# A graph layer on one core: a block cut with a short column, six node chunks ahead of the edges, and another share of row transfers for SyncE

## The chip, the cores and the metric

The kernel runs on one core of a Trainium2 chip. A core has TensorE (PE), VectorE (DVE), ScalarE (ACT), GpSimd (POOL) and SyncE (SP), each with its own instruction queue; SP, ACT and POOL can issue DMAs. The metric is the device time of one execution in microseconds (us), as the median of several runs; lower is better.

## The reference

There are N = 100000 nodes of F = 32 floats and E = 25000 edges sorted by their target `dst`, each with `edge_attr` of 2 heads x 32. Cut to what matters:

```
h  = relu(layernorm(x))
en = (h @ W2s + b2s)[src]; ev = (h @ W2d + b2d)[dst]      # per edge, 2 heads x 32
e  = sum(leaky_relu(en + ev) * attn)                        # one score per edge and head
alpha = softmax of e over the edges with the same dst
msg = softmax(en * edge_attr * alpha) over the 32 features
out = x + (h + segment_sum(msg over dst), heads summed) @ W1 + b1
```

So every node has a dense part (`x + h @ W1 + b1`), and the nodes that are a `dst` of some edge get the sum of messages on top.

## The kernel before, in words

**Nodes.** The 100000 nodes stand on 125 partitions and are done in M = 13 chunks of about 1 MB: load, layernorm on DVE (L1155 to L1166) with a square and a square root on ACT, transposes and products on PE, four additions on DVE (L1174), and a store to `out`. The buffers `xm` are three (`XB`), so chunk m + 3 is loaded after the store of chunk m.

**Edges.** The edges stand on 128 partitions in 196 columns, in two blocks: columns 0 to 63 and 64 to 195. For each column the 128 rows of `x` named by `src` and the 128 named by `dst` must be fetched into `ends`. POOL does this with one indirect DMA per column and side (L568), as the first thing it does and without waiting for a result. SP fetches the `src` side of the last SINGLE = 8 columns instead, one DMA of 128 bytes per row (L539), after it loaded the address of each row into a register.

The edges are then worked in 13 groups g of 16 columns (the last two have 12 and 8). The outer loop of DVE, ACT and PE runs over g. One pass of it holds the layernorm and products of edge group g, node chunk m = MBEFORE + g as long as there is one, and for g = 4 to 11 also the last stage (`third`) of one of eight parts of block 0. MBEFORE chunks are done before the loop, one after the other. The softmax of block 0 lies between g = 3 and g = 4, and that of block 1 behind the loop; then come the eleven parts of block 1 with 12 columns each. `third` ends with the final rows of its columns in `base` (L1375), counted by the semaphore `s_row`.

**Stores.** A row of an edge goes to `out` only if it is the last one of its target in the partition; the other rows get the address NOWHERE, and their DMA is skipped. Since these rows replace what the node chunks stored, nobody may store one before all 13 chunks have been stored. POOL stores one column per indirect DMA (L634) once its gathers are issued. Columns 0 to 5 (STORED = 6) are stored by SP row by row (L553), and columns 6 to 8 (ASTORED = 3) by ACT (L791). SP's order is: loads, the fetches, then this wait, then the stores:

```
            sp.wait_ge(s_row, 1)
            sp.wait_ge(s_row_idx, 16)
            for b in range(XB):
                sp.wait_ge(s_store[b], 32 * len(range(b, M, XB)))
```

The last node chunk is stored by ACT at the start of the pass behind the one that worked on it: `if m == M: node_store(m - 1)` with m = MBEFORE + g.

**Padding.** 25000 edges don't fill 128 x 196 places. Before, the last partition of block 1 has 44 real columns and is filled up from the first edges.

Of the kernel before, what the change touches and what calls it, by code (L numbers as in the profile page):

```python
# [5 lines left out]
def gnn_kernel(nc, x, src, dst, edge_attr, W1, b1, W2s, b2s, W2d, b2d, attn, out):  # L6
    fp32, bf16, i32 = mybir.dt.float32, mybir.dt.bfloat16, mybir.dt.int32
    ALU, ACT, AX = mybir.AluOpType, mybir.ActivationFunctionType, mybir.AxisListType
    ds = bass.ds
# [11 lines left out]

    EP = 128
# [7 lines left out]
    LASTROW = E - EDGE0[1] - (EP - 1) * CB  # L30
    PADS = CB - LASTROW
# [3 lines left out]
    SINGLE = 8  # L35
# [3 lines left out]
    STORED = 6  # L39
# [6 lines left out]
    assert C % G == 0 and CA % G == 0 and 0 < LASTROW <= CB and EARLY <= G  # L46
# [64 lines left out]
    MBEFORE = 2  # L111
# [10 lines left out]
    r_e = edge_attr.rearrange("e h f -> e (h f)")  # L122

    ctx = ExitStack()
    with ctx:
# [45 lines left out]

        single_idx = sb("single_idx", [1, EP * SINGLE], i32)

        src_far = sb("src_far", [EP, SINGLE], i32)
        scat_far = sb("scat_far", [EP, POOL0], i32)
# [30 lines left out]
        store_idx = sqm[0:1].rearrange("p n f -> p (n f)")[:, 0:EP * POOL0].bitcast(i32)  # L206
# [107 lines left out]
        src_single = nc.dram_tensor("src_single", [EP * SINGLE, 1], i32, kind="Internal").ap()  # L314
        scat_rows = nc.dram_tensor("scat_rows", [EP * POOL0, 1], i32, kind="Internal").ap()
# [20 lines left out]
        s_far = sem("s_far")  # L336
        s_scat_far = sem("s_scat_far")
# [114 lines left out]
        def rows_full(k):  # L452
            return ((0, EP, CA),) if k == 0 else ((0, EA, CB), (EA, EP - 1, CB), (EP - 1, EP, LASTROW))

        def gathered(g):
            c0, n = GROUPS[g]
            early = EARLY if g == 0 else 0
            single = SINGLE if g == NG - 1 else 0
            return 16 * (2 * (n - early) - single)

        IDX_DMAS = (1, 3 + (PADS > 0))

        def load_indices(engine, k, tile, of, done):
            c0 = COL0[k]
            for p0, p1, n in rows_full(k):
                e0 = EDGE0[k] + p0 * COLS[k]
                engine.dma_start(tile[p0:p1, c0:c0 + n],
                                 of[e0:e0 + (p1 - p0 - 1) * COLS[k] + n].rearrange("(p c) -> p c", c=n)).then_inc(done[k], 16)
            if k == 1 and PADS:
                engine.dma_start(tile[EP - 1:EP, C - PADS:C], of[0:PADS].rearrange("(p c) -> p c", p=1)).then_inc(done[k], 16)  # L470

        EXT_DMAS = 6
# [24 lines left out]
        def _(sp):  # L497
            load_indices(sp, 0, dst_idx, dst, s_dst)

            sp.wait_ge(s_pads, 1)  # L500
            one_row = lambda a, b: dst[a:b].rearrange("(p c) -> p c", p=1)
            sp.dma_start(dst_ext[0:1, 1:CA + 2], one_row(0, CA + 1)).then_inc(s_ext, 16)
            for k, p0, p1 in ((0, 1, EA + 1), (0, EA + 1, EP), (1, 0, EA), (1, EA, EP - 1)):
                n = COLS[k]
                sp.dma_start(dst_ext[p0:p1, EXT0[k]:EXT0[k] + n + 2],
                             bass.AP(tensor=dst.tensor, offset=dst.offset + EDGE0[k] + p0 * n - 1, ap=[[n, p1 - p0], [1, n + 2]])
                             ).then_inc(s_ext, 16)
            sp.dma_start(dst_ext[EP - 1:EP, EXT0[1]:EXT0[1] + LASTROW + 1], one_row(E - LASTROW - 1, E)).then_inc(s_ext, 16)
# [3 lines left out]
            def load_attr(k):  # L512
                for p0, p1, n in rows_full(k):
                    e0 = EDGE0[k] + p0 * COLS[k]
                    sp.dma_start(er[p0:p1, COL0[k]:COL0[k] + n, :],
                                 r_e[e0:e0 + (p1 - p0 - 1) * COLS[k] + n, :].rearrange("(p c) j -> p c j", c=n)
                                 ).then_inc(s_attr[k], 16)
                if k == 1 and PADS:
                    sp.dma_start(er[EP - 1:EP, C - PADS:C, :], r_e[0:PADS, :].rearrange("(p c) j -> p c j", p=1)
                                 ).then_inc(s_attr[1], 16)  # L520
# [4 lines left out]
            load_indices(sp, 1, dst_idx, dst, s_dst)  # L525
            load_attr(0)
            for m in range(1, XB):
                move(sp, m, True)
            load_attr(1)

            sp.wait_ge(s_single_idx, 32)
            for e0 in range(0, EP * SINGLE, AT_ONCE):
                e1 = min(e0 + AT_ONCE, EP * SINGLE)
                _, nodes = nc.values_load_multi_w_load_instructions(
                    single_idx[0:1, e0:e1], engines=[mybir.EngineType.SP], min_val=0, max_val=(N - 1) * ROW_BYTES,
                    skip_runtime_bounds_check_because="src has nodes of x")
# [18 lines left out]
            sp.wait_ge(s_single_scat, 16 * EP * STORED)  # L555

        @block.gpsimd
        def _(pool):
# [22 lines left out]
            with pool.If(flag != 0):  # L581
# [19 lines left out]
                for k in (0, 1):  # L601
                    rows_of = lambda v: v[EDGE0[k]:EDGE0[k] + EP * COLS[k], :].rearrange("(p c) w -> p (c w)", p=EP)
                    nc.gpsimd.dma_start(src_idx[:, block_cols(k)], rows_of(src_sorted)).then_inc(s_reload, 16)
                    nc.gpsimd.dma_start(flat(er[:, block_cols(k), :]), rows_of(attr_sorted)).then_inc(s_reload, 16)
                one = lambda a, b: dst_sorted[a:b, :].rearrange("(p c) w -> p (c w)", p=1)
                nc.gpsimd.dma_start(dst_ext[0:1, 1:CA + 2], one(0, CA + 1)).then_inc(s_reload, 16)
                for k, p0 in ((0, 1), (1, 0)):
                    n = COLS[k]
                    nc.gpsimd.dma_start(dst_ext[p0:p0 + EP - 1, EXT0[k]:EXT0[k] + n + 2],
                                        bass.AP(tensor=dst_sorted.tensor, offset=dst_sorted.offset + EDGE0[k] + p0 * n - 1,  # L610
                                                ap=[[n, EP - 1], [1, n + 2]])).then_inc(s_reload, 16)
                nc.gpsimd.dma_start(dst_ext[EP - 1:EP, EXT0[1]:EXT0[1] + CB + 1], one(EP * C - CB - 1, EP * C)).then_inc(s_reload, 16)
# [31 lines left out]
            for t, (c0, n) in enumerate(GROUPS3):  # L644
# [15 lines left out]
        def _(act):  # L660
            load_indices(act, 0, src_idx, src, s_src)
            load_indices(act, 1, src_idx, src, s_src)
# [12 lines left out]
            act.wait_ge(s_far, 1)  # L675
            act.dma_start(src_single.rearrange("(p c) w -> p (c w)", c=SINGLE), src_far[:]).then_inc(s_single_idx, 16)
            act.wait_ge(s_single_idx, 16)
            act.dma_start(single_idx[0:1, 0:EP * SINGLE], src_single.rearrange("(a p) w -> a (p w)", a=1)).then_inc(s_single_idx, 16)
# [116 lines left out]
            for g, (c0, n) in enumerate(GROUPS):  # L795
# [205 lines left out]
        def _(dve):  # L1001
# [3 lines left out]
            V.memset(dst_ext[96:EP, EXT0[1] + LASTROW:C + 4], NOWHERE).then_inc(s_pads, 1)  # L1005
# [24 lines left out]
            with dve.If(flag != 0):  # L1030
                for k in (0, 1):
                    dve.wait_ge(s_attr[k], 16 * IDX_DMAS[k])
                dve.wait_ge(s_border, 16)
                dve.wait_ge(s_iota, 3)
# [8 lines left out]
                        lambda: V.tensor_scalar(smaller, own_dst, float(N), None, ALU.is_ge),  # L1043
                        lambda: V.scalar_tensor_tensor(place, own_no, -float(E), smaller, ALU.add, ALU.mult))
# [25 lines left out]
                dve.wait_ge(s_reload, 16 * 9)  # L1070
# [13 lines left out]
            V.tensor_scalar(src_far[:], src_idx[:, SINGLE0:C], float(ROW_BYTES), None, ALU.mult).then_inc(s_far, 1)  # L1084
# [5 lines left out]
            real, keep, moved = reset[:], reset_head[:], reset_tail[:]  # L1090
# [93 lines left out]
            def edge_norm(g):  # L1184
# [11 lines left out]
                dve.wait_ge(s_gather[g], gathered(g))  # L1196
                if g == NG - 1:
# [45 lines left out]
            def softmax(k):  # L1243
# [7 lines left out]
                if k:  # L1251

# [242 lines left out]
```

## Time and profile before

| | us |
|---|---|
| median of 3 runs | 729.79 (729.54 to 730.4) |
| the profiled execution | 730.42 |
| its span | 728.8 |
| POOL busy | 549.7 (75%) |
| DVE busy | 494.7 (68%) |
| PE busy | 309.8 (43%) |
| ACT busy | 182.6 (25%) |

The span is the time from the first to the last event in the trace. Instructions that only issue a DMA on SP or ACT are not counted as busy there; in the rows they stand under SPq and ACTq.

### The profile page before, as it was taken

The page shows a single profiled execution, that of the slowest core. Times are in us where ns is not written, and L with a number is a line of the kernel's source. Part 1 is how long each engine was busy: PE and PEld are TensorE (multiplying, and loading weights), DVE is VectorE, ACT ScalarE, POOL GpSimd, SP SyncE. Part 2 cuts the span into 40 slices and gives each one's busy share as a digit, 9 for nine tenths or more (in the row PEclk, how much of TensorE's full clock was granted, in tenths as well). Part 3 has the DMA queues.
Part 4 walks back from the last instruction along what each step waited for, and adds up shares of the span by engine and source line. Part 5 has one row for each costly group of instructions (what it writes and reads, how often), then busy time and mean ns, then how long its engine had stood idle before and what let it go on. Part 6 is the DMA issues. An engine that isn't in the chain of part 4 may idle for free.

```text
span 728.8 us, 10319 instructions
## 1 busy us (share of the span) xinstructions
PE 309.8 (43%) x1873; PEld 250.4 (34%) x1873; DVE 494.7 (68%) x790; ACT 182.6 (25%) x278; POOL 549.7 (75%) x579
## 2 busy tenths in 40 slices
PE   0055559562546447370837473765112211112820
PEld 0055347451344336260635353543011100112710
DVE  6844998848868486847787785764876666766540
ACT  2112332212134142423333332432112111131110
POOL 6777777777777777777777777777777777777776
PEclk9996787795768858695768777876655555555555
DMA  5983440432041322222040301110000000000000
GB/s 142 277 162 79 120 126 15 126 72 70 13 106 36 70 71 71 70 70 72 14 128 13 98 15 35 50 41 8 9 10 10 13 14 13 13 12 13 15 13 11
DMA packets 28117, 42.20 MB, mean 58 GB/s; under 512 B 15246, under 2 KB 24542, under 8 KB 24794
## 3 DMA queue, kind: packets, MB, share of 16 engines
q10 hardware_dynamic: 5351, 22.80, 10.5%
q0 software_dynamic: 18336, 8.85, 7.7%
q1 hardware_dynamic: 4364, 9.89, 5.6%
q14 instruction: 51, 0.42, 0.2%
q8 instruction: 15, 0.25, 0.1%
HBM read 26.08 MB, written 16.05 MB: 58 GB/s over the span
## 4 chain that ended last, share of the span: by engine, by line
POOL 48%; issue 20%; DVE 10%; PE 8%; ACTq 8%; ACT 4%; DMA 1%; POOLq 0%; DVEq 0%
POOL ends L568 46%; ACTq L791 7%; PE ps_b L929 2%; POOL out_dram L634 2%; PE ps_en L994 2%; PE ps_te L922 1%; ACT ends L762 1%; PE ps_s L964 1%; ACT ut L768 1%; ACTq L784 1%; DVE ends L1334 1%; DVE fwd L1456 1%; DVE er L1448 1%; DVE er L1324 1%; DVE ps_few L1322 0%
## 5 line engine op out<-in xcount | busy, mean ns | idle before, releaser
L568 POOL DMA_INDIRECT ends<-in_x_dram,dst_idx x196 | 186.3, 951 | 59.8 <-issue 59.8
L634 POOL DMA_INDIRECT out_dram<-ends,scat_idx x187 | 182.8, 977 | 57.1 <-issue 56.5
L568 POOL DMA_INDIRECT ends<-in_x_dram,src_idx x188 | 177.9, 946 | 59.2 <-issue 57.0
L897 PE MATMUL ps_te<-ident,xce 128*128 128x128 f32 x98 | 27.5, 435 | 158.6 <-DVE xce L1209 141.8
L876 PE MATMUL ps_om<-w_blocks,htm 128*125 128x128 f32 x400 | 76.3, 318 | 0.0
L897 PEld LDWEIGHTS ps_te<-ident,xce 128*128 128x128 f32 x98 | 17.5, 217 | 165.8 <-DVE xce L1209 144.2
L922 PE MATMUL ps_te<-ident,ends 128*128 128x128 f32 x49 | 15.7, 394 | 131.6 <-ACT ends L762 126.7
L1174 DVE TENSOR_TENSOR xm<-ps_om,xm 125x512 f32<-125x512 f32 x50 | 33.4, 686 | 51.7 <-PE ps_om L876 51.7
L876 PEld LDWEIGHTS ps_om<-w_blocks,htm 128*125 128x125 f32 x400 | 65.1, 205 | 0.0
L863 PE MATMUL ps_tm<-ident,xcm 125*128 125x125 f32 x200 | 35.4, 306 | 46.9 <-DVE xcm L1166 35.9
L922 PEld LDWEIGHTS ps_te<-ident,ends 128*128 128x128 f32 x49 | 7.3, 189 | 135.7 <-ACT ends L762 129.3
L703 ACT ACTIVATE htm<-ps_tm 128x500 f32<-128x500 f32 x50 | 29.4, 588 | 74.5 <-PE ps_tm L863 74.5
L875 PE MATMUL ps_om<-bias_parts,ones 128*125 128x128 bf16 x200 | 46.2, 231 | 0.0
L863 PEld LDWEIGHTS ps_tm<-ident,xcm 125*128 125x128 f32 x200 | 26.3, 159 | 51.1 <-issue 23.5
L964 PE MATMUL ps_s<-w2s_blocks,hte 128*128 128x256 f32 x98 | 39.4, 494 | 0.0
L964 PE MATMUL ps_s<-w2d_blocks,hte 128*128 128x256 f32 x98 | 38.9, 488 | 0.0
L1375 DVE TENSOR_TENSOR ends<-ps_b,ends 128x256 f32<-128x256 f32 (+1 forms) x30 | 11.2, 374 | 39.8 <-PE ps_b L929 39.8
L719 ACT ACTIVATE small_s<-ps_s 128x512 f32<-128x512 f32 (+1 forms) x25 | 14.7, 589 | 89.9 <-PE ps_s L964 89.9
L1199 DVE TENSOR_REDUCE ps_few<-ends 128x32 f32<-128x1024 f32 (+2 forms) x13 | 15.1, 1160 | 30.8 <-DMA ends<-in_x_dram,dst_idx 30.8
L690 ACT ACTIVATE sqm<-xcm 125x2048 f32<-125x2048 f32 (+1 forms) x13 | 24.0, 1845 | 42.0 <-DVE xcm L1158 42.0
L1161 DVE TENSOR_REDUCE varm<-sqm 125x64 f32<-125x2048 f32 (+1 forms) x13 | 28.6, 2203 | 8.5 <-ACT sqm L690 8.5
L929 PE MATMUL ps_b<-w_blocks,ut 128*128 128x128 f32 x98 | 27.5, 414 | 13.3 <-ACT ut L768 13.3
(204 smaller groups left out, 828.5 us busy)
## 6 DMA issues: line engine op xcount, KB each, us to landing
ends<-in_x_dram SPq DMA_DIRECT2D x1024, 0.1 KB
out_dram<-ends SPq DMA_DIRECT2D x768, 0.1 KB
out_dram<-xm ACTq DMA_DIRECT2D x12, 896.0 KB
xm<-in_x_dram ACTq DMA_DIRECT2D x9, 896.0 KB
out_dram<-ends ACTq DMA_DIRECT2D x384, 0.1 KB
er<-in_edge_attr_2x_dram SPq DMA_DIRECT2D x1, 3696.0 KB
ends<-in_x_dram,dst_idx POOLq DMA_INDIRECT x196, 2.4
ends<-in_x_dram,src_idx POOLq DMA_INDIRECT x188, 2.4
```

The source lines that it names most:

```text
L568: nc.gpsimd.indirect_dma_start(ends[:, side, j, :], None, x, bass.IndirectOffsetOnAxis(ap=idx[:, j:j + 1], axis=0)).then_inc(done, 16)
L634: nc.gpsimd.indirect_dma_start(out, bass.IndirectOffsetOnAxis(ap=idx, axis=0), of, None, bounds_check=largest, oob_is_err=False).then_inc( ...
L703: nc.scalar.activation(htm[u % 2][:], ps_tm[:, 0:4 * PN], ACT.Relu).then_inc(s_htm, 1)
L791: act.dma_start(out_bytes[ds(v, ROW_BYTES)], base[p:p + 1, j, :].bitcast(u8), bounds_check="skip_entire_dma").then_inc(s_act_scat, 16)
L863: t = nc.tensor.transpose(ps_tm[:, g * PN:(g + 1) * PN], flat(xcm[:, a:a + G, :]), ident[0:PN, 0:PN])
L875: nc.tensor.matmul(o, ones[:, 0:PN], biased("b1"), start=True, stop=False)
L876: mm = nc.tensor.matmul(o, htm[u % 2][:, g * PN:(g + 1) * PN], w1_blocks[:], start=False, stop=True)
L897: t = nc.tensor.transpose(ps_te[:, o * EP:(o + 1) * EP], flat(xce[:, side, c + a * G:c + (a + 1) * G, :]), ident[0:EP, 0:EP])
L922: mm = nc.tensor.transpose(ps_te[:, a * EP:(a + 1) * EP], flat(run_t[k][u % 2][:, c + a * G:c + (a + 1) * G, :]), ident[0:EP, 0:EP])
L929: mm = nc.tensor.matmul(ps_b[0:EP, a * G * F:(a + 1) * G * F], ut[:, a * EP:(a + 1) * EP], w1_blocks[:], start=True, stop=True)
L964: mm = nc.tensor.matmul(o, rows_t[a], w[:], start=False, stop=f == len(factors) - 1)
L1174: V.tensor_tensor(o, ps_om[u % 2][0:PN, :], o, ALU.add).then_inc(s_done, 1)
```

## The change

1. The edges of block 1 are laid out another way: column 64 (SHORT_COL) holds a real edge only on the first SHORT = 40 partitions, and all other places hold real edges. POOL leaves column 64 out, in its gathers and its stores. SP fetches its 2 x 40 rows first and stores its 40 rows last. Some small DVE steps mask the places without an edge.
2. SINGLE goes from 8 to 5: SP fetches the `src` side of five columns, and POOL takes over three.
3. STORED goes from 6 to 9: SP stores columns 0 to 8, ACT columns 9 to 11, and POOL starts at column 12 (POOL0).
4. MBEFORE goes from 2 to 6: six node chunks lie ahead of the loop over g, and the remaining seven in the passes g = 0 to 6.

```diff
-    SINGLE = 8
+    SINGLE = 5
...
-    STORED = 6
+    STORED = 9
...
-    LASTROW = E - EDGE0[1] - (EP - 1) * CB
-    PADS = CB - LASTROW
+    SHORT = E - EP * (C - 1)
+    SHORT_COL = CA
...
-    MBEFORE = 2
+    MBEFORE = 6
...
+            for e0 in range(0, 2 * SHORT, AT_ONCE):
...
+                for e, v in enumerate(nodes, e0):
+                    p, side = e // 2, e % 2
+                    sp.dma_start(ends[p:p + 1, side, SHORT_COL, :].bitcast(u8), x_bytes[ds(v, ROW_BYTES)]).then_inc(s_short, 16)
...
-            sp.wait_ge(s_single_scat, 16 * EP * STORED)
+            sp.wait_ge(s_row, FIRST3[T0[1]] + 1)
+            for e0 in range(0, SHORT, STORED_AT_ONCE):
...
+                    sp.dma_start(out_bytes[ds(v, ROW_BYTES)], base[p:p + 1, SHORT_COL, :].bitcast(u8), bounds_check="skip_entire_dma"
+                                 ).then_inc(s_single_scat, 16)
+            sp.wait_ge(s_single_scat, 16 * (EP * STORED + SHORT))
...
-                    if side == 0 and j >= SINGLE0:
+                    if j == SHORT_COL or side == 0 and j >= SINGLE0:
...
                     for j in range(max(c0 + c, POOL0), c0 + c + m):
+                        if j == SHORT_COL:
+                            continue
...
-                step(V.tensor_scalar(real[:, b], here[k], float(N), None, ALU.is_lt))
...
-            step(V.tensor_tensor(cont[:], cont[:], real, ALU.mult))
-            step(V.tensor_tensor(cnext[:], cnext[:], real, ALU.mult))
...
+                if g == GA:
+                    dve.wait_ge(s_short, 16 * 2 * SHORT)
...
+                    low = score[:, :, SHORT_COL]
+                    step(V.scalar_tensor_tensor(low, low, short_real[:, 0:1], short_low[:], ALU.mult, ALU.add))
```

How the order of DVE changes behind the layernorm of its second node chunk: the rows are its instructions in program order. L1155 begins a node chunk, L1166 ends its layernorm, L1174 adds its product, L1199 begins an edge group. Before:

```order
L1166 TENSOR_TENSOR xcm<-xcm,ps_few 125x2048
L1174 TENSOR_TENSOR xm<-ps_om,xm 125x512 x2
L1199 TENSOR_REDUCE ps_few<-ends 128x32
L1201 SCALAR_TENSOR_TENSOR xce<-ps_few,ends 128x1024
L1155 TENSOR_REDUCE ps_few<-xm 125x64
L1174 TENSOR_TENSOR xm<-ps_om,xm 125x512 x2
L1204 TENSOR_REDUCE vare<-sqe 128x32
```

Now, at the same place (L1202 is the former L1155, L1213 the former L1166, L1221 the former L1174):

```order
L1213 TENSOR_TENSOR xcm<-xcm,ps_few 125x2048
L1221 TENSOR_TENSOR xm<-ps_om,xm 125x512 x4
L1202 TENSOR_REDUCE ps_few<-xm 125x64
L1205 SCALAR_TENSOR_TENSOR xcm<-ps_few,xm 125x2048
L1208 TENSOR_REDUCE varm<-sqm 125x64
L1211 RECIPROCAL ps_few<-stdm 125x64
```

The second chunk is now finished and the third follows; the first edge group comes only behind the sixth. Four full chunks have moved ahead of it on DVE, and on ACT and PE with it.

At the end of SP's program, each TENSOR_LOAD puts 32 row addresses into registers, and the DMAs behind it use them. Before, the last rows are:

```order
L548 TENSOR_LOAD sqm
L553 DMA out_dram<-ends 1x128 x32
L548 TENSOR_LOAD sqm
L553 DMA out_dram<-ends 1x128 x32
L125 UNCONDITIONAL_BRANCH
```

Now they are:

```order
L576 TENSOR_LOAD sqm
L581 DMA out_dram<-ends 1x128 x32
L586 TENSOR_LOAD sqm
L590 DMA out_dram<-ends 1x128 x32
L586 TENSOR_LOAD sqm
L590 DMA out_dram<-ends 1x128 x8
L136 UNCONDITIONAL_BRANCH
```

The first pair stands 24 times before and 36 times now, and the 40 stores of column 64 come behind it.

## Rows read from the trace of the kernel before

**Rows 1.** The page, part 4: shares of the span in the chain that ended last.

```profile
POOL 48%; issue 20%; DVE 10%; PE 8%; ACTq 8%; ACT 4%; DMA 1%; POOLq 0%; DVEq 0%
```

**Rows 2.** The page, part 5: POOL's groups; busy us, mean ns, idle before, releaser.

```profile
L568 POOL DMA_INDIRECT ends<-in_x_dram,dst_idx x196 | 186.3, 951 | 59.8 <-issue 59.8
L634 POOL DMA_INDIRECT out_dram<-ends,scat_idx x187 | 182.8, 977 | 57.1 <-issue 56.5
L568 POOL DMA_INDIRECT ends<-in_x_dram,src_idx x188 | 177.9, 946 | 59.2 <-issue 57.0
```

**Rows 3.** Timeline of POOL around the change-over and at the end: start, duration.

```profile
483.82 0.94 POOL L568 DMA_INDIRECT ends<-in_x_dram,dst_idx  x1 [0.30 <-issue]
485.07 1.01 POOL L634 DMA_INDIRECT out_dram<-ends,scat_idx  x1 [0.30 <-issue]
...
724.92 0.97 POOL L634 DMA_INDIRECT out_dram<-ends,scat_idx  x1 [0.30 <-issue]
726.20 0.97 POOL L634 DMA_INDIRECT out_dram<-fix_rows,fix_idx  x1 [0.30 <-issue]
```

**Rows 4.** Timeline of DVE: the final rows of the last twelve columns.

```profile
704.01 0.42 DVE L1375 TENSOR_TENSOR ends<-ps_b,ends 128x256 f32<-128x256 f32 x1 [2.94 <-PE ps_b L929]
705.39 0.29 DVE L1375 TENSOR_TENSOR ends<-ps_b,ends 128x128 f32<-128x128 f32 x1 [0.95 <-PE ps_b L929]
```

**Rows 5.** Timeline of SP's queue, merged over the span: start, duration, count.

```profile
18.42 450.50 SPq L539 DMA_DIRECT2D ends<-in_x_dram  x1024
482.51 241.80 SPq L553 DMA_DIRECT2D out_dram<-ends  x768
```

**Rows 6.** Waits of SP's queue: us in total, times, longest.

```profile
SPq L545 <- DMA out_dram<-xm: 11.3, 1, 11.3
```

**Rows 7.** Timeline of ACT's queue: the store of the last node chunk.

```profile
476.97 0.78 ACTq L492 DMA_DIRECT2D out_dram<-xm  x2
```

**Rows 8.** Windows: length; PE, PEld, DVE, ACT, POOL busy (count); clock, DMA share, GB/s.

```profile
25.75:49.66 23.91, 10.27 (x64) 9.71 (x64) 12.40 (x9) 5.89 (x7) 18.12 (x20) 1.00 1.01 223
49.66:70.48 20.82, 7.92 (x44) 7.54 (x45) 11.01 (x9) 4.20 (x6) 15.69 (x17) 0.59 0.40 74
70.48:97.93 27.45, 17.73 (x118) 15.10 (x117) 24.96 (x30) 8.27 (x13) 20.77 (x22) 0.81 0.37 89
97.93:126.99 29.06, 19.34 (x118) 16.14 (x117) 25.14 (x30) 8.27 (x13) 21.97 (x24) 0.77 0.33 85
126.99:155.27 28.28, 18.55 (x119) 15.74 (x118) 25.04 (x29) 8.35 (x13) 21.46 (x23) 0.82 0.35 87
166.07:207.35 41.28, 20.62 (x104) 16.38 (x105) 31.79 (x59) 9.53 (x15) 31.22 (x34) 0.65 0.17 39
207.35:242.75 35.40, 19.32 (x126) 16.13 (x124) 28.47 (x39) 13.97 (x20) 26.81 (x29) 0.81 0.29 72
249.34:286.36 37.02, 19.67 (x103) 16.18 (x103) 28.43 (x39) 12.20 (x18) 28.17 (x30) 0.68 0.18 43
446.24:476.60 30.36, 15.57 (x90) 12.37 (x90) 23.58 (x38) 10.54 (x16) 22.93 (x25) 0.78 0.19 48
476.60:498.00 21.40, 11.72 (x50) 8.33 (x50) 15.39 (x34) 6.28 (x11) 16.53 (x17) 0.70 0.14 36
```

**Rows 9.** Timeline of SP's queue in four windows: its fetches.

```profile
18.42 42.66 SPq L539 DMA_DIRECT2D ends<-in_x_dram  x69
...
59.96 39.95 SPq L539 DMA_DIRECT2D ends<-in_x_dram  x92
...
102.18 97.91 SPq L539 DMA_DIRECT2D ends<-in_x_dram  x228
...
199.86 100.35 SPq L539 DMA_DIRECT2D ends<-in_x_dram  x234
```

**Rows 10.** The same in two windows: its stores.

```profile
482.51 47.49 SPq L553 DMA_DIRECT2D out_dram<-ends  x191
...
530.09 194.22 SPq L553 DMA_DIRECT2D out_dram<-ends  x577
```

More of the change, by code:

```diff
@@ L45, in gnn_kernel, with rows_of_block, second @@
     POOL0 = STORED + ASTORED
-    assert C % G == 0 and CA % G == 0 and 0 < LASTROW <= CB and EARLY <= G
+    assert C % G == 0 and CA % G == 0 and 0 < SHORT < EP and EARLY <= G
+    def rows_of_block(k):
+        if k == 0:
+            return ((0, EP, 0, CA),)
+        def second(p0, p1):
+            if p1 <= SHORT:
+                return p0, p1, EDGE0[1] + p0 * CB, CB
+            return p0, p1, EDGE0[1] + SHORT + p0 * (CB - 1) - 1, CB - 1
+        return tuple(second(*p) for p in ((0, 32), (32, SHORT), (SHORT, SHORT + 80), (SHORT + 80, EP)))
     def block_cols(k):
@@ L121, in gnn_kernel @@
     WEIGHT_DMAS = 16 * 7
-    r_e = edge_attr.rearrange("e h f -> e (h f)")
     ctx = ExitStack()
@@ L170, in gnn_kernel @@
         scat_idx = sb("scat_idx", [EP, C], i32)
-        single_idx = sb("single_idx", [1, EP * SINGLE], i32)
-        src_far = sb("src_far", [EP, SINGLE], i32)
-        scat_far = sb("scat_far", [EP, POOL0], i32)
+        single_idx = sb("single_idx", [1, 2 * SHORT + EP * SINGLE], i32)
+        src_far = sb("src_far", [EP, 2 + SINGLE], i32)
+        scat_far = sb("scat_far", [EP, POOL0 + 1], i32)
+        short_real = sb("short_real", [EP, 1])
+        short_pad = sb("short_pad", [EP, 1])
+        short_low = sb("short_low", [EP, H])
+        short_no = sb("short_no", [EP, 1])
         fix_f = sb("fix_f", [EP, 2])
@@ L336, in gnn_kernel @@
         s_far = sem("s_far")
+        s_short_set = sem("s_short_set")
+        s_short = sem("s_short")
         s_scat_far = sem("s_scat_far")
@@ L449, in biased @@
             return bias_parts[:, c0:c1]
-        def rows_full(k):
-            return ((0, EP, CA),) if k == 0 else ((0, EA, CB), (EA, EP - 1, CB), (EP - 1, EP, LASTROW))
         def gathered(g):
@@ L458, in gathered, with load_attr, load_ext, part @@
             single = SINGLE if g == NG - 1 else 0
-            return 16 * (2 * (n - early) - single)
-        IDX_DMAS = (1, 3 + (PADS > 0))
+            short = 2 if g == GA else 0
+            return 16 * (2 * (n - early) - single - short)
+        IDX_DMAS = (1, 4)
         def load_indices(engine, k, tile, of, done):
[L464 to L472, printed above, removed]
+            for p0, p1, e0, step in rows_of_block(k):
+                engine.dma_start(tile[p0:p1, block_cols(k)],
+                                 bass.AP(tensor=of.tensor, offset=of.offset + e0, ap=[[step, p1 - p0], [1, COLS[k]]])
+                                 ).then_inc(done, 16)
+        def load_attr(engine, k, of, done):
+            for p0, p1, e0, step in rows_of_block(k):
+                engine.dma_start(flat(er[p0:p1, block_cols(k), :]),
+                                 bass.AP(tensor=of.tensor, offset=of.offset + e0 * HF,
+                                         ap=[[step * HF, p1 - p0], [1, COLS[k] * HF]])).then_inc(done, 16)
+        EXT_DMAS = 8
+        def load_ext(engine, of, done):
+            def part(p0, p1, c, n, e, step):
+                engine.dma_start(dst_ext[p0:p1, c:c + n],
+                                 bass.AP(tensor=of.tensor, offset=of.offset + e, ap=[[step, p1 - p0], [1, n]])).then_inc(done, 16)
+            part(0, 1, 1, CA + 1, 0, CA)
+            part(1, EA + 1, 0, CA + 2, CA - 1, CA)
+            part(EA + 1, EP, 0, CA + 2, (EA + 1) * CA - 1, CA)
+            c = EXT0[1]
+            part(0, SHORT, c, CB + 2, EDGE0[1] - 1, CB)
+            first = EDGE0[1] + SHORT * CB
+            part(SHORT, SHORT + 80, c + 2, CB, first, CB - 1)
+            part(SHORT + 80, EP - 1, c + 2, CB, first + 80 * (CB - 1), CB - 1)
+            part(EP - 1, EP, c + 2, CB - 1, E - CB + 1, CB - 1)
+            part(SHORT, EP, c, 2, first - 1, CB - 1)
         def here_of(v, k):
@@ L497, in _ @@
         def _(sp):
-            load_indices(sp, 0, dst_idx, dst, s_dst)
+            load_indices(sp, 0, dst_idx, dst, s_dst[0])
             sp.wait_ge(s_pads, 1)
[L501 to L507, printed above, removed]
@@ L508, in _ @@
-            sp.dma_start(dst_ext[EP - 1:EP, EXT0[1]:EXT0[1] + LASTROW + 1], one_row(E - LASTROW - 1, E)).then_inc(s_ext, 16)
+            load_ext(sp, dst, s_ext)
             sp.dma_start(border[:], dst[EDGE0[1] - 1:EDGE0[1]].rearrange("(a c) -> a c", a=1).to_broadcast([EP, 1])
                          ).then_inc(s_border, 16)
[L512 to L520, printed above, removed]
@@ L523, in _ @@
             sp.wait_ge(s_w, WEIGHT_DMAS)
             move(sp, 0, True)
-            load_indices(sp, 1, dst_idx, dst, s_dst)
-            load_attr(0)
+            load_indices(sp, 1, dst_idx, dst, s_dst[1])
+            load_attr(sp, 0, edge_attr, s_attr[0])
             for m in range(1, XB):
                 move(sp, m, True)
-            load_attr(1)
-            sp.wait_ge(s_single_idx, 32)
+            load_attr(sp, 1, edge_attr, s_attr[1])
+            sp.wait_ge(s_single_idx, 48)
+            for e0 in range(0, 2 * SHORT, AT_ONCE):
+                e1 = min(e0 + AT_ONCE, 2 * SHORT)
+                _, nodes = nc.values_load_multi_w_load_instructions(
+                    single_idx[0:1, e0:e1], engines=[mybir.EngineType.SP], min_val=0, max_val=(N - 1) * ROW_BYTES,
+                    skip_runtime_bounds_check_because="src and dst have nodes of x")
+                for e, v in enumerate(nodes, e0):
+                    p, side = e // 2, e % 2
+                    sp.dma_start(ends[p:p + 1, side, SHORT_COL, :].bitcast(u8), x_bytes[ds(v, ROW_BYTES)]).then_inc(s_short, 16)
@@ L554, in _ @@
                                  ).then_inc(s_single_scat, 16)
-            sp.wait_ge(s_single_scat, 16 * EP * STORED)
+            sp.wait_ge(s_row, FIRST3[T0[1]] + 1)
+            for e0 in range(0, SHORT, STORED_AT_ONCE):
+                e1 = min(e0 + STORED_AT_ONCE, SHORT)
+                _, nodes = nc.values_load_multi_w_load_instructions(
+                    store_idx[:, EP * POOL0 + e0:EP * POOL0 + e1], engines=[mybir.EngineType.SP], min_val=0,
+                    max_val=(N - 1) * ROW_BYTES, skip_runtime_bounds_check_because="a DMA to NOWHERE is skipped")
+                for p, v in enumerate(nodes, e0):
+                    sp.dma_start(out_bytes[ds(v, ROW_BYTES)], base[p:p + 1, SHORT_COL, :].bitcast(u8), bounds_check="skip_entire_dma"
+                                 ).then_inc(s_single_scat, 16)
+            sp.wait_ge(s_single_scat, 16 * (EP * STORED + SHORT))
         @block.gpsimd
@@ L601, in _ @@
                 for k in (0, 1):
[L602 to L612, printed above, removed]
+                    load_indices(nc.gpsimd, k, src_idx, src_sorted, s_reload)
+                    load_attr(nc.gpsimd, k, attr_sorted, s_reload)
+                load_ext(nc.gpsimd, dst_sorted, s_reload)
                 nc.gpsimd.dma_start(border[:], bass.AP(tensor=dst_sorted.tensor, offset=dst_sorted.offset + EDGE0[1] - 1,
@@ L660, in _ @@
         def _(act):
-            load_indices(act, 0, src_idx, src, s_src)
-            load_indices(act, 1, src_idx, src, s_src)
+            load_indices(act, 0, src_idx, src, s_src[0])
+            load_indices(act, 1, src_idx, src, s_src[1])
             for dest, w in zip(w_all, (W2s, W2d, W1)):
@@ L673, in _ @@
             act.dma_start(attn_all, attn.rearrange("a h f -> a (h f)").to_broadcast([P, HF])).then_inc(s_w, 16)
[L675 to L678, printed above, removed]
+            act.wait_ge(s_far, 4)
+            act.dma_start(src_single[0:2 * SHORT, :].rearrange("(p c) w -> p (c w)", c=2), src_far[0:SHORT, 0:2]).then_inc(s_single_idx, 16)
+            act.dma_start(src_single[2 * SHORT:2 * SHORT + EP * SINGLE, :].rearrange("(p c) w -> p (c w)", c=SINGLE), src_far[:, 2:2 + SINGLE]
+                          ).then_inc(s_single_idx, 16)
+            act.wait_ge(s_single_idx, 32)
+            act.dma_start(single_idx[:], src_single.rearrange("(a p) w -> a (p w)", a=1)).then_inc(s_single_idx, 16)
             act.wait_ge(s_const, 1)
@@ L1004, in _ @@
             V.memset(dst_ext[0:1, 0:1], NOWHERE)
-            V.memset(dst_ext[96:EP, EXT0[1] + LASTROW:C + 4], NOWHERE).then_inc(s_pads, 1)
+            V.memset(dst_ext[96:EP, C + 3:C + 4], NOWHERE).then_inc(s_pads, 1)
+            V.memset(short_real[:], 0.0).then_inc(s_short_set, 1)
+            V.memset(short_pad[:], 1.0).then_inc(s_short_set, 1)
+            V.memset(short_low[:], -BIG).then_inc(s_short_set, 1)
+            dve.wait_ge(s_short_set, 3)
+            V.memset(short_real[0:SHORT, :], 1.0).then_inc(s_short_set, 1)
+            V.memset(short_pad[0:SHORT, :], 0.0).then_inc(s_short_set, 1)
+            V.memset(short_low[0:SHORT, :], 0.0).then_inc(s_short_set, 1)
+            dve.wait_ge(s_short_set, 6)
             V.memset(xce_flat[:, 0:NB + G * HF], 0.0).then_inc(s_clear, 1)
@@ L1033, in _ @@
                 dve.wait_ge(s_border, 16)
-                dve.wait_ge(s_iota, 3)
+                dve.wait_ge(s_iota, 4)
                 own_dst = dst_f[:, 0:C]
@@ L1069, in _ @@
                     dve.wait_ge(s_colscat, 48 * c + 48)
-                dve.wait_ge(s_reload, 16 * 9)
+                dve.wait_ge(s_reload, 16 * (2 * sum(IDX_DMAS) + EXT_DMAS + 1))
                 for k in (0, 1):
@@ L1308, in softmax @@
                 dve.wait_ge(s_right, 2 * H * (k + 1))
-                V.tensor_copy(fix_base[:, k, :], base[:, COL0[k], :]).then_inc(s_softmax, 1)
+                if k:
+                    step(V.tensor_scalar(fix_base[:, k, :], base[:, SHORT_COL + 1, :], short_pad[:, 0:1], None, ALU.mult))
+                    V.scalar_tensor_tensor(fix_base[:, k, :], base[:, SHORT_COL, :], short_real[:, 0:1], fix_base[:, k, :],
+                                           ALU.mult, ALU.add).then_inc(s_softmax, 1)
+                else:
+                    V.tensor_copy(fix_base[:, k, :], base[:, COL0[k], :]).then_inc(s_softmax, 1)
             def third(t):
@@ L1355, in third @@
                 dve.wait_ge(s_msg, t + 1)
-                V.scalar_tensor_tensor(msg[:, :, 0], before[:, :, n - 1], cont[:, c0:c0 + 1],
-                                       msg[:, :, 0], ALU.mult, ALU.add).then_inc(s_carried, 1)
+                if c0 == SHORT_COL:
+                    V.scalar_tensor_tensor(msg[:, :, 0], msg[:, :, 0], short_real[:, 0:1],
+                                           before[:, :, n - 1], ALU.mult, ALU.add).then_inc(s_carried, 1)
+                else:
+                    V.scalar_tensor_tensor(msg[:, :, 0], before[:, :, n - 1], cont[:, c0:c0 + 1],
+                                           msg[:, :, 0], ALU.mult, ALU.add).then_inc(s_carried, 1)
                 dve.wait_ge(s_carried, t + 1)
```

34 lines of the change are left out of this document (21 added, 13 removed).

## The prediction, made before the changed kernel was run

> **What bounds the kernel now.** I read the page's chain first: POOL holds 48% of it, "issue" 20%, and no other engine more than 10% [rows 1]. Then POOL's groups: 384 gathers and 187 stores, whose idle time is nearly all "issue", which means that they wait for nobody [rows 2]. The timeline gives the pitch: 1.25 us from one gather to the next operation, and 1.28 us from one store to the next (726.20 - 724.92) [rows 3]. 384 x 1.25 = 480 us, and 189 stores (187 and two corrections) x 1.277 = 241 us; with 3.8 us ahead and 1.6 us behind that is the span of 728.8 us, within 3 us. So POOL bounds the kernel from one end to the other.
>
> Two things lie close beneath. DVE delivers the last twelve columns at 704.43 and 705.68 [rows 4]. Behind the first of these times POOL still has twelve columns and a correction to store: 13 x 1.277 = 16.6 us plus 1.6 us at the end. From 704.4 that would end at 722.6, so the compute path has 6.2 us to spare. SP issues its last store at 482.51 + 241.80 = 724.3 [rows 5], only 4 us ahead of the end. SP's stores begin at 482.51 because they had waited 11.3 us for a node chunk's store to land [rows 6], the one that ACT issued at 476.97 [rows 7]: 5.5 us from issue to landing.
>
> **The change, part by part.**
>
> POOL. It gains three gathers (the `src` side of three columns) and loses two (column 64): 385, +1.25 us. It loses three columns of stores and column 64: -4 x 1.277 = -5.1 us. If POOL stayed the bound, that is 3.9 us less.
>
> The small DVE steps of the short column are put at nothing. Four masking steps go and some tiny ones come, ahead of the node chunks, where the start of SP's fetches at 18.42 is set by its own queue of loads; were they all exposed, it would be a microsecond or two.
>
> The node chunks. A chunk ahead of the loop costs 23.9 us, from its start at 25.75 to that of the next at 49.66; DVE is busy in 12.4 of them, so the steps wait for each other, and no earlier work is there to fill in [rows 8]. Four more of them put the first edge group, at 70.48 before, at 70.5 + 4 x 23.9 = 166.1.
>
> The passes that still hold a node chunk follow. Their lengths, without the waits for a gather between the windows, are 27.5, 29.1, 28.3 and, with the softmax of block 0, 41.3 us for g = 0 to 3, and 35.4 and 37.0 us for g = 4 and 5 [rows 8]. The seventh now has the half chunk, as g = 10 had before: 30.4 us. All their gathers will have landed (POOL's 224th gather is issued at 4 + 224 x 1.25 = 284), so nothing is added for them. The sum is 228.9 us, and the last node chunk is finished at 166.1 + 228.9 = 395.0. With 0.4 us to ACT's issue and 5.5 us to land, SP may store from 401 on, 81.5 us earlier than before. SP is free before that: its fetches stood at 623 after about 300 us, and the pace was then 100.35 / 234 = 0.43 us, so 720 of them end near 342 [rows 9]. It stands idle for some 60 us.
>
> SP's stores. There were 768, now there are 1152 + 40 = 1192. The mean price was 241.80 / 768 = 0.315 us [rows 5], which gives 375 us. But the pace was 47.6 us for the first 191 and 194.2 us for the other 577 [rows 10]: skipped rows are cheaper. Counting in the edge list, 28 of the first 191 rows go to a node and 361 of the other 577. Two equations give 0.405 us for a stored row and 0.222 us for a skipped one, loads of addresses included. Of the 1152 rows of columns 0 to 8, 630 go to a node, and of the 40 rows of column 64, 30: 660 x 0.405 + 532 x 0.222 = 385.5 us. I take this one, since it uses the rows that will be stored; 375 is the low bound. The start at 401 makes the last issue at 786.5. Its landing takes about as long as POOL's did, 1.6 us: span 788.
>
> In the profiled execution the time was 730.42 with a span of 728.8, so 1.6 us are added: 789.7; and this execution was 0.6 us over the median of the three runs. **Forecast: 789 us.** The change moves the bound from POOL to SP, which has 81 us more time and 424 stores more, worth 144 us; 81.5 against 143.7 us is a loss of 62.2 us, of which 2.9 us (POOL's end at 727.2 against SP's 724.3) were slack.
>
> The DMA page of the Trainium skill, "DMA: Bandwidth & Descriptors" (section "Anatomy of one DMA"), puts most of a DMA's fixed cost of about 2 us into its completion, says that one can "emit a lot of descriptors before the incremental cost shows up", and gives about 50 ns for the sequencer's dispatch. By that figure, an estimate, 1192 stores would be issued in 60 us, and SP would be no bound at all. The trace contradicts it for single small rows with a register address: 0.315 us each [rows 5], with nothing waited for between them.
>
> **The compute path** gets late too, but less. In the old order DVE stood waiting for gathers; in the new one it is behind them. Group g = 7 begins at 395.0; g = 7 to 10 have 16 columns and no node chunk. The nearest rows: 21.4 us for the pass with 12 columns and no chunk, and 30.4 us for 16 columns with half a chunk [rows 8]; a full chunk costs 37.0 - 30.4 = 6.6 us more than a half, so without any it is about 24 us. Then g = 11 begins near 491 and g = 12 near 513, against 498.0 before: 15 us late. With the 6.2 us that it had to spare, the end would come 9 us later than before, at a span of 737.6, or 739 as a median. With 21.4 us as the lower bound for each of the four passes it is 4 us late, and that is hidden; with 30.4 us it is 40 us late, and the end is near 763. All these lie below SP's end.
>
> **Rivals.**
> (a) SP doesn't bind, compute does: 739 us. For it: the chain above. Against it: SP would have to store 1192 rows in 336 us, 0.28 us each; the pace of the first 191 rows was 0.249 us, but of the others 0.337 us [rows 10]. Chance 0.04.
> (b) Faster: POOL stays the bound, and the time is 729.8 - 3.9 = 726 us. It needs SP's start at about 340, when its fetches end: 340 + 385 = 725. The node chunks would have to be finished 61 us sooner than my sum. The floor of that is DVE's busy time alone: 25.75 + 5 x 12.40 + 11.0 + 187.4 (its busy time in the seven passes) = 286 [rows 8]. So a much better overlap of the chunks decides it, from 60 us of the 109 us of idle time on; the waits are in the order of the code, which didn't change inside a chunk or a pass. The skill's rule above would lead to the same or to rival (a), by cheap issues: chance 0.03 for both roads to "faster".
> (c) The change does what it should, but gains and losses cancel, within 0.2% (1.5 us): 0.01.
> The forecast has 0.92.
>
> **Numbers.** SP's end moves one for one with the node chunks' end and with the price of a store. Ends of the range: at the low side the mean price (375 us) and chunks 6 us quicker than the sum, 773; at the high side stores that meet POOL's gathers until 486 as SP's fetches did (0.43 us where 0.315 us was the later pace, on a third of them at most, but many there are skipped), up to 10 us, and chunks 3 us slower: 802. Range 771 to 802, which leaves out rivals (a) to (c) and a little of the forecast's own. A measurement tells 0.2% from no change, about 1.5 us. Faster 0.03, same 0.01, slower 0.96.
>
> **What would show it.** In the profile after: the first edge group of DVE near 166; SP's fetches end near 342 and its stores begin near 401, with a wait of 60 us for a node chunk's store; 1152 stores in some 371 us and 40 more in 14 us; POOL with idle time for a result ahead of columns of block 1, and done near 737, some 50 us before the end; the chain of waits made of SP's issues in its last part. The forecast is wrong if the chunks ahead of the loop take much less than 23.9 us each, or if the stores take less than 0.3 us each when nothing else is fetched.

## The result, and the profile after

The changed kernel takes 789.96 us (median of 3 runs, 787.52 to 790.25) against 729.79 us before: a ratio of 1.081 with a 95% interval of 1.079 to 1.083. It is slower, 1 us from the forecast of 789 us, inside the range.

SP's queue over the whole span, merged: start, duration and count of the DMAs issued. These are the rows that answer to [rows 5].

```profile
23.23 49.58 SPq L559 DMA_DIRECT2D ends<-in_x_dram  x80
75.09 275.31 SPq L567 DMA_DIRECT2D ends<-in_x_dram  x640
401.31 371.24 SPq L581 DMA_DIRECT2D out_dram<-ends  x1152
774.80 12.06 SPq L590 DMA_DIRECT2D out_dram<-ends  x40
```

The fetches end at 350.4, the stores begin at 401.31 and end at 786.9, and the span is 788.3 us. Between fetches and stores lies one wait (SP's queue: us in total, times, longest), which answers to [rows 6]:

```profile
SPq L573 <- DMA out_dram<-xm: 48.6, 1, 48.6
```

It is the wait for the last node chunk's store. ACT issued that store at 395.66, 81.3 us earlier than in [rows 7], and SP's wait for it ended at 399.1, 3.4 us later. The other 2.2 us until the first store go to the load of its row addresses; in e3 below, where SP waits for nothing at this place, the first store also comes 2.3 us behind the last fetch. The issue in ACT's queue:

```profile
395.66 0.77 ACTq L528 DMA_DIRECT2D out_dram<-xm  x2
```

What the other engines do in the last 58 us is best seen in windows (length; PE, PEld, DVE, ACT, POOL busy; clock, DMA share, GB/s). The first two answer to rows of [rows 8], the middle two are passes without a node chunk:

```profile
25.90:49.70 23.80, 10.14 (x64) 9.59 (x64) 12.38 (x10) 5.89 (x7) 18.01 (x20) 1.00 1.07 214
166.00:193.46 27.46, 17.74 (x118) 15.09 (x117) 24.96 (x29) 8.26 (x13) 20.76 (x23) 0.81 0.42 89
395.54:418.45 22.91, 13.02 (x58) 9.76 (x58) 17.01 (x30) 6.92 (x11) 17.42 (x19) 0.78 0.17 37
418.45:440.15 21.70, 11.84 (x58) 9.00 (x58) 16.82 (x30) 8.21 (x12) 16.52 (x18) 0.76 0.10 13
710.00:730.00 20.00, 2.60 (x9) 1.30 (x7) 1.90 (x7) 0.28 (x1) 12.79 (x14) 0.50 0.05 11
730.00:788.00 58.00, 0.00 (x0) 0.00 (x0) 0.00 (x0) 0.00 (x0) 0.00 (x0) 0.50 0.00 1
```

From 730 on nothing is busy, and yet the kernel runs for 58 us more: SP issues one 128-byte store after another, and issuing does not count as busy. The granted clock of the same pass (the second row) is 0.81 before and after, so the engines did not run at a lower clock there. The page's chain of waits gives SP's queue 0%. It answers to [rows 1]:

```profile
DVE 37%; PE 29%; ACT 9%; ACTq 8%; issue 7%; POOL 1%; SPq 0%; DMA 0%; DVEq 0%; POOLq 0%
```

This chain ends with POOL's last operation, at 726.14, and says nothing of the last 60 us. The row that gives the end away is the merged SP queue above.

POOL, which bound the kernel before, is done 60 us before SP. Its timeline at the change-over and at the end (as [rows 3]):

```profile
486.29 0.95 POOL L605 DMA_INDIRECT ends<-in_x_dram,dst_idx  x1 [0.30 <-issue]
487.54 1.01 POOL L664 DMA_INDIRECT out_dram<-ends,scat_idx  x1 [0.30 <-issue]
...
726.14 0.97 POOL L664 DMA_INDIRECT out_dram<-fix_rows,fix_idx  x1 [0.31 <-issue]
```

It ends where it did before. It waited for results three times, 2.4 us at the longest, where the waits before were of 0.3 us (waits: us in total, times, longest):

```profile
POOL out_dram L664 <- DVE ends L1438: 3.9, 3, 2.4
```

DVE's timeline shows why: the last edge group begins at 504.83, against 498.03 before, and the last rows come at 710.11 where [rows 4] had 704.01.

```profile
504.83 0.68 DVE L1248 TENSOR_REDUCE ps_few<-ends 128x16 f32<-128x512 f32 x1
...
710.11 0.42 DVE L1438 TENSOR_TENSOR ends<-ps_b,ends 128x256 f32<-128x256 f32 x1 [2.60 <-PE ps_b L964]
```

### The profile page after: what moved, and what is told of

It is laid out like the page before. It is cut to its first block, busy times and chain, and to the rows that moved or that the text cites. A ratio compares the mean times of both kernels' runs of the same rounds, so it can differ in the third digit from the quotient of the medians.

```text
span 788.3 us, 10573 instructions
## 1 busy us (share of the span) xinstructions
PE 317.4 (40%) x1873; PEld 258.4 (33%) x1873; DVE 496.8 (63%) x798; ACT 183.4 (23%) x278; POOL 547.3 (69%) x576
## 4 chain that ended last, share of the span: by engine, by line
DVE 37%; PE 29%; ACT 9%; ACTq 8%; issue 7%; POOL 1%; SPq 0%; DMA 0%; DVEq 0%; POOLq 0%
ACTq L826 7%; PE ps_om L911 6%; PE ps_s L999 6%; PE ps_tm L898 4%; DVE xcm L1205 4%; DVE ps_few L1202 4%; PE ps_te L932 3%; DVE xcm L1213 2%; PE ps_b L964 2%; DVE xm L1221 2%; DVE xce L1250 2%; DVE ps_few L1248 2%; DVE varm L1208 2%; PE ps_en L1029 2%; DVE vare L1253 2%
## 5 line engine op out<-in xcount | busy, mean ns | idle before, releaser
L605 POOL DMA_INDIRECT ends<-in_x_dram,src_idx x190 | 180.4, 950 | 60.0 <-issue 57.7
L664 POOL DMA_INDIRECT out_dram<-ends,scat_idx x183 | 178.5, 976 | 58.8 <-issue 54.9
L911 PE MATMUL ps_om<-w_blocks,htm 128*125 128x128 f32 x400 | 81.4, 332 | 0.0
L898 PE MATMUL ps_tm<-ident,xcm 125*128 125x125 f32 x200 | 40.5, 339 | 98.6 <-DVE xcm L1213 87.5
L1221 DVE TENSOR_TENSOR xm<-ps_om,xm 125x512 f32<-125x512 f32 x50 | 33.9, 689 | 73.3 <-PE ps_om L911 73.2
L911 PEld LDWEIGHTS ps_om<-w_blocks,htm 128*125 128x125 f32 x400 | 69.5, 218 | 0.0
L898 PEld LDWEIGHTS ps_tm<-ident,xcm 125*128 125x128 f32 x200 | 29.5, 176 | 104.2 <-DVE xcm L1213 65.3
L910 PE MATMUL ps_om<-bias_parts,ones 128*125 128x128 bf16 x200 | 47.9, 240 | 0.0
L1266 DVE TENSOR_TENSOR leak<-ps_s,small_s 128x512 f32<-128x512 f32 (+1 forms) x25 | 16.9, 677 | 30.1 <-ACT small_s L753 30.1
```

Of the source, the lines that this page charges most:

```text
L605: nc.gpsimd.indirect_dma_start(ends[:, side, j, :], None, x, bass.IndirectOffsetOnAxis(ap=idx[:, j:j + 1], axis=0)).then_inc(done, 16)
L664: nc.gpsimd.indirect_dma_start(out, bass.IndirectOffsetOnAxis(ap=idx, axis=0), of, None, bounds_check=largest, oob_is_err=False).then_inc( ...
L898: t = nc.tensor.transpose(ps_tm[:, g * PN:(g + 1) * PN], flat(xcm[:, a:a + G, :]), ident[0:PN, 0:PN])
L910: nc.tensor.matmul(o, ones[:, 0:PN], biased("b1"), start=True, stop=False)
L911: mm = nc.tensor.matmul(o, htm[u % 2][:, g * PN:(g + 1) * PN], w1_blocks[:], start=False, stop=True)
L1221: V.tensor_tensor(o, ps_om[u % 2][0:PN, :], o, ALU.add).then_inc(s_done, 1)
```

## The experiments

Two theories. **A**: SP's row-by-row stores set the end; they start when the last node chunk has landed or when SP's fetches are issued, whichever is later, and take a price per row. **B**: what costs the time is the six chunks ahead of the edges, or the short column, by way of the compute engines. Where a diff is against the kernel before, the text says so; all others are against the changed kernel. The ratios are to the kernel before, run beside them.

**e1: six columns of stores again.**

```diff
-    STORED = 9
+    STORED = 6
```

> The changed kernel with STORED = 6 again; everything else, six chunks ahead included, stays. Theory A (SP's stores from 401 us on set the end): 808 stores, 389 x 0.405 + 379 x 0.222 + 14 = 256 us, so SP is done near 657; POOL then binds with 385 gathers and 188 stores and corrections, 487.5 + 240 + 1.6, span 729.2, time about 731. Rival B (the chunks ahead and the late edge groups cost the time): STORED doesn't matter, and the time stays near 785 or at least above 740.

Measured: 731.46 us, ratio 1.0023 (1.0013 to 1.0032). SP's queue:

```profile
400.24 241.78 SPq L581 DMA_DIRECT2D out_dram<-ends  x768
644.19 12.06 SPq L590 DMA_DIRECT2D out_dram<-ends  x40
```

SP is done at 656, and POOL issues its last operation at 727.34. The six chunks ahead are still there, and 58.5 of the 60 us are gone. That is A; B falls as the main cause.

**e2: two chunks ahead again, nine columns of stores kept.**

```diff
-    MBEFORE = 6
+    MBEFORE = 2
```

> The changed kernel with MBEFORE = 2 again; the stores of nine columns and the short one stay. Theory A: SP's stores start where they did in the kernel before, near 482.5, and take 383 to 386 us: last issue near 867, time 870. Rival B (the chunks ahead are what costs): without them the time falls, below 760.

Measured: 869.18 us, ratio 1.191 (1.189 to 1.193). The stores start at 480.30 and have the same length:

```profile
480.30 371.28 SPq L581 DMA_DIRECT2D out_dram<-ends  x1152
853.84 12.06 SPq L590 DMA_DIRECT2D out_dram<-ends  x40
```

The six chunks ahead therefore are the part of the change that helps: they bring the end of SP's stores 79 us forward. Theory B had the sign wrong.

**e3: the kernel before, with six chunks ahead alone** (diff against the kernel before).

```diff
-    MBEFORE = 2
+    MBEFORE = 6
```

> The kernel before with MBEFORE = 6 alone. Theory A: SP's 1024 fetches end at 469 as before, its 768 stores start there and not at 482.5 and end near 711; POOL binds; the last edge group is 5 to 7 us late against 6.2 us to spare, so the time is 729.8 to 731, the same within 0.2%. Rival B: 10 us or more above the kernel before.

Measured: 731.44 us, ratio 1.0027 (1.0018 to 1.0036): 2.0 us slower by the ratio. The stores start at 469.65, behind the fetches, and end at 711.8:

```profile
18.41 448.92 SPq L539 DMA_DIRECT2D ends<-in_x_dram  x1024
469.65 242.12 SPq L553 DMA_DIRECT2D out_dram<-ends  x768
```

The last edge group starts at 505.30, 7.3 us late, and POOL waits for more than 0.3 us at two places, the longer one 1.49 us, and ends at 727.19 + 0.97. A had the mechanism right; the size lies just above the bound that it gave.

**e4: four chunks ahead.**

```diff
-    MBEFORE = 6
+    MBEFORE = 4
```

> The changed kernel with MBEFORE = 4. Theory A: two chunks go back from 23.8 us ahead of the loop to passes that are about 15 us longer for them, in which nothing waits for gathers; nodes are done near 422, SP's stores start near 427 and end near 812, time about 815. Rival B (chunks ahead cost 9 us each on the path of the edges): about 770.

Measured: 812.45 us, ratio 1.113 (1.111 to 1.115). The stores run from 425.37 to 796.5 and column 64 until 810.8. The last edge group starts at 494.44, earlier than before the change: with four chunks ahead the edges are not late.

**e5 and e6: a version balanced by theory A.** SP gets a sixth column to fetch into its idle time and stores seven columns; e5 has four chunks ahead and e6 five.

```diff
-    SINGLE = 5
+    SINGLE = 6
...
-    STORED = 9
+    STORED = 7
...
-    MBEFORE = 6
+    MBEFORE = 4
```

> The changed kernel with MBEFORE = 4, SINGLE = 6 and STORED = 7, chosen by theory A so that SP and POOL end together. Theory A: SP's fetches end near 403, its stores start at 425, as with MBEFORE = 4 before, and take 283 + 14 us, so they end near 723; POOL has 384 gathers and 187 stores and corrections, one gather less and two stores more than in that run, and ends near 725.5 in span: time about 727, 0.4% below the kernel before. Rival B (the short column or the chunks ahead have a price of their own): 730 or more.

> The same with MBEFORE = 5. Theory A: SP's stores start 12 us earlier, near 413, and end near 711, so SP has 12 us to spare; POOL binds as with MBEFORE = 4 unless the edge groups come late: the last one lies between 494.4 (MBEFORE = 4) and 504.8 (MBEFORE = 6), near 496 to 500. Time 727 to 728.5.

Measured: e5 726.99 us, ratio 0.9955 (0.9941 to 0.9968); e6 727.37 us, ratio 0.9957 (0.9943 to 0.9970). Both beat both kernels, and they can't be told apart. The queue of e5, and POOL's end in it:

```profile
75.09 330.03 SPq L567 DMA_DIRECT2D ends<-in_x_dram  x768
426.46 284.04 SPq L581 DMA_DIRECT2D out_dram<-ends  x896
712.80 12.01 SPq L590 DMA_DIRECT2D out_dram<-ends  x40
```

```profile
722.46 0.97 POOL L664 DMA_INDIRECT out_dram<-ends,scat_idx  x1 [0.30 <-issue]
723.73 0.97 POOL L664 DMA_INDIRECT out_dram<-fix_rows,fix_idx  x1 [0.30 <-issue]
```

SP ends at 724.8 and POOL at 724.7: the two are level, and POOL has two operations less than before. Those two are 2 x 1.28 = 2.6 us of the 3.3 us that e5 gains.

**e7: eight chunks ahead, with SP's stores made short.**

```diff
-    STORED = 9
+    STORED = 6
...
-    MBEFORE = 6
+    MBEFORE = 8
```

> The changed kernel with MBEFORE = 8 and STORED = 6: SP has little to do and ends near 634, so what the chunks ahead cost the compute path stands alone. Passes without a chunk take 22 us here (measured, not the 24 us of the prediction): the last edge group starts near 523, 25 us after the kernel before, against 6 us to spare: span 747, time about 749. If the chunks ahead cost the path nothing: 731.

Measured: 751.08 us, ratio 1.028 (1.026 to 1.030). SP ends at 631.6. The last edge group starts at 523.64, and POOL waits for rows:

```profile
POOL out_dram L664 <- DVE ends L1438: 21.6, 7, 8.1
```

So rival (a) of the prediction is a real mechanism: chunks ahead make the edges late, by 25.6 us with eight, 6.8 with six, and none with four, against the kernel before. Against e2, which has the short column too, it is 28.5 and 9.7 us, since its last edge group starts at 495.14. In the changed kernel it hides below SP.

**e8: the same stores, all skipped.** The addresses of columns 0 to 11 all become NOWHERE, for SP and for ACT, so these rows are missing from its output.

```diff
-            V.tensor_scalar(scat_far[:, 0:POOL0], moved[:, 0:POOL0], float(NOWHERE), float(ROW_BYTES), ALU.add, ALU.mult
+            V.memset(scat_far[:, 0:POOL0], NOWHERE * ROW_BYTES
                             ).then_inc(s_scat_far, 1)
```

> The changed kernel with the addresses of columns 0 to 11 all set to NOWHERE, so SP issues the same 1152 DMAs and the hardware skips each of them; these rows are left out of the output. It prices an issue apart from its transfer. If a skipped row costs 0.222 us as the two equations gave: 1152 in 256 us, then 14 us, SP done near 671, and POOL binds at a time of 729 to 731. If a DMA costs 0.32 us whether it is skipped or not: SP ends near 786 and nothing changes, 790.

Measured: 726.76 us (2 runs), ratio 0.9949 (0.9931 to 0.9967).

```profile
399.95 265.99 SPq L581 DMA_DIRECT2D out_dram<-ends  x1152
```

A skipped row costs 265.99 / 1152 = 0.231 us. The changed kernel's 371.24 us then leave (371.24 - 522 x 0.231) / 630 = 0.398 us for a stored one. The time fell 2 to 4 us below the expected one; ACT's rows were skipped too, which the expectation had left out. One batch of ACT's in the changed kernel, and the same one here:

```profile
701.05 5.61 ACTq L826 DMA_DIRECT2D out_dram<-ends  x20
```

```profile
691.81 3.53 ACTq L826 DMA_DIRECT2D out_dram<-ends  x20
```

The last rows of DVE come at 700.25 instead of 710.11, although the last edge group starts only 1 us earlier: from its start to the last rows it is 196.4 us here and 205.3 in the changed kernel. SP's stores, which are cheap here as well, are not the reason: in e1 and e7 SP is done at 656 and 632, and the same stretch takes 205.6 and 206.0 us. POOL then waits for no more than 0.3 us at a time and ends at 723.05 + 0.97.

**e9: the short column alone**, with the three numbers of the kernel before.

```diff
-    SINGLE = 5
+    SINGLE = 8
...
-    STORED = 9
+    STORED = 6
...
-    MBEFORE = 6
+    MBEFORE = 2
```

> The short column alone: the changed kernel with SINGLE = 8, STORED = 6 and MBEFORE = 2, the numbers of the kernel before. Theory A puts the start of SP's stores at the later of two ends: its own fetches, or the node chunks. Here the fetches are later: 80 until 75 us, then 1024 at 0.43 us end near 515, against 480 for the nodes. The stores take 242 + 14 us: last issue near 771, time about 774. If the short column costs SP only its own 120 DMAs (about 50 us) in a gap that was free: 730.

Measured: 769.82 us, ratio 1.055 (1.051 to 1.059).

```profile
76.06 432.72 SPq L567 DMA_DIRECT2D ends<-in_x_dram  x1024
511.09 241.98 SPq L581 DMA_DIRECT2D out_dram<-ends  x768
755.24 12.06 SPq L590 DMA_DIRECT2D out_dram<-ends  x40
```

Here the fetches decide the start of the stores, not the node chunks: SP had no free time for 80 more. DVE's last edge group waits 13.2 us for them too and starts at 509.78, and POOL, made late by that, ends at 732.8, still well ahead of SP. The short column takes three operations off POOL (two gathers and one store), but only pays if SP is relieved elsewhere.

**e10: eight columns of stores.**

```diff
-    STORED = 9
+    STORED = 8
```

> The changed kernel with STORED = 8, another point on the line of theory A: 543 rows are stored at 0.398 us and 481 skipped at 0.231 us, 327 us, and 14 us for column 64, from 401 on: last issue near 742, time about 745. By one mean price per DMA (0.3222 us, as in the changed kernel): 746. If anything besides SP's stores held the end of the changed kernel, the time falls by less than 44 us.

Measured: 744.45 us, ratio 1.020 (1.016 to 1.024).

```profile
400.46 327.74 SPq L581 DMA_DIRECT2D out_dram<-ends  x1024
```

Column 64 ends at 742.5. One column less takes 44.7 us off the span (788.3 - 743.6); 43.5 us of it are the shorter stage of stores (371.24 - 327.74), and 0.9 us the earlier start. The two prices of e8 gave 327 us for this stage, the mean price of the changed kernel 330.

## Why the prediction was right, point by point

The time and the mechanism came out as forecast: SP's stores set the end. Of the steps behind that, the landing, the end of the fetches, the compute path and the chain of waits were off, and none of them moved the end.

- **The node chunks.** 23.9 us each ahead of the loop: measured 23.80 for the first; the first edge group was put at 166.1 and stands at 166.00. The end of the last chunk was put at 395.0, and the next pass starts at 395.54; SP's start was put at 401 and is 401.31. No large errors cancel in this: the seven passes took 27.5, 29.1, 28.2, 41.8, 35.3, 37.1 and 30.6 us, none more than 0.5 us from the sum's. This term rested on the order of the code staying fixed inside a chunk and a pass, and it did. One name in it was wrong: the 5.5 us from ACT's issue to SP's first store were called landing, but in the kernel before SP's wait ended at 480.3, 3.3 us after the issue, and 2.2 us were the load of addresses. Their sum is the same in both kernels.
- **The price of SP's stores.** 1152 rows in 371.2 us by the two equations, 371.24 measured; the mean price of before would have missed by 10 us. The single prices are a little off, 0.405 and 0.222 against 0.398 and 0.231 (e8). They cancel because the mix changed little: 389 stored and 379 skipped rows before, 630 and 522 now. With stored rows alone the same equations would miss by 0.007 us a row. The 40 rows of column 64 were put at 14.4 us; they took 12.06, and 2.3 us for the loads of addresses stand ahead of them.
- **The fetches.** Put at an end of 342, measured 350.4. They began at 23.23 instead of 18.42, behind a wait of 3.3 us for their addresses, where the prediction had put the start as unchanged, and a gap of 2.3 us lies between column 64 and the rest. The first 80 went at 49.58 / 80 = 0.62 us, the pace of the first 69 in [rows 9]. SP's wait was 48.6 us rather than 60. All this hides behind the node chunks.
- **The compute path** was the term that was mis-sized. I took 24 us for a pass without a node chunk and put the last edge group 15 us late; the four passes take 22.9, 21.7, 22.8 and 21.5 us, g = 11 takes 20.4 instead of 22, and it was 6.8 us late. POOL was to be done near 737 and was done at 727.1. It did not matter here, but it decides e3 and e7.
- **The chain of waits** was to show SP's issues in its last part. It doesn't; this step missed. Whoever trusts that view alone would look at DVE and PE.
- **Rival (a)**, compute as the bound, is a mechanism of this kernel, shown by e7, and lies some 60 us lower in the changed one, where POOL is done at 727.1 and SP at 786.9. **Rival (b)** needed SP to start near 340; the last node chunk's store held it until 399.1.
- **The estimate from the page.** The section "Anatomy of one DMA" of the Trainium skill ("DMA: Bandwidth & Descriptors") that the prediction drew on describes a DMA that GpSimd issues; its 50 ns and its remark on many descriptors stand for that path. The prediction carried them over to SP, to get 60 us for 1192 stores and a part of the chance of rivals (a) and (b). The runs contradict that: even a single row that moves nothing costs SP 0.231 us (e8), the load of its address included.
- **The sum.** SP's end is start plus stages in every run in which it binds (e2, e4, e9, e10): with the starts 480.30, 425.37, 511.09 and 400.46, the last issues came at 865.9, 810.8, 767.3 and 742.5, and the profiled executions took 869.0, 813.9, 770.4 and 745.3, each 2.8 to 3.1 us longer. In the changed kernel it is 786.9 and 790.0. Nothing else is needed to explain the 60 us.

## What to carry to other kernels

Work that is handed to a queue to relieve the bound must be priced per item and laid behind the moment from which the queue may start: here 0.40 us for a stored row and 0.23 us for a skipped one, from the landing of the last node chunk and one load of addresses on. Moving that moment earlier was the good part of this change, worth 79 us to SP, and the load was then raised by 144 us; the balanced version (e5) gains 0.45%. A queue that only issues DMAs appears neither in busy time nor, here, in the chain of waits, so its merged timeline should be read for each kernel that loads it.

## What the runs showed of the hardware that was not expected

- A skipped DMA is not free: 0.231 us against 0.398 us for one of 128 bytes. The prediction had it nearly so, at 0.222; e8 shows it by itself.
- The same 1152 stores took 371.24, 371.28 and 371.14 us in three runs, with starts up to 79 us apart. In the changed kernel the first 317 of them lie beside POOL's gathers and took 84.9 us; in e2 the first 318 lie nearly all behind them and took 85.4 us. So POOL's gathers did not slow SP's stores, of which by the edge list about a quarter were stored rows there. SP's fetches are another matter: in e9 they went at 80.27 / 190 = 0.42 us beside the gathers (from 400 to 480 us), and the last 60, behind the gathers, at 21.84 / 60 = 0.36 us. Whether the gathers are the reason was not tried.
- Stores that ACT issues between its activations delay the compute path: with skipped ones (e8) ACT's 384 rows took 69.1 us instead of 103.3 us to issue, and the last rows came 9.9 us earlier, of which 1 us was there before they began.
- In several passes a POOL DMA that starts about when DVE's scan does takes 0.4 us longer. In the changed kernel's timelines of POOL and of DVE:

```profile
404.90 0.94 POOL L605 DMA_INDIRECT ends<-in_x_dram,src_idx  x1 [0.30 <-issue]
406.15 1.36 POOL L605 DMA_INDIRECT ends<-in_x_dram,dst_idx  x1 [0.30 <-issue]
```

```profile
406.07 0.69 DVE L1425 TENSOR_TENSOR_SCAN ends<-cont_f,ends 128x256 f32<-128x256 f32 x1
```

  That the scan is the cause was not tried.
